# Where the first loads of a fused layer chain are issued: small loads ahead of x, the first tiles of x and the angles on ScalarE's queue

**Profiler page.** The page is one execution under the profiler, slowest core; times in us unless marked ns, Lnnn a source line. Parts: engine busy times, 40 slices in busy tenths (PEclk is TensorE's granted clock), DMA queues, the critical chain, the costliest instruction groups (busy, mean ns, idle before and its releaser), DMA issues.

```text
span 578.7 us, 17950 instructions
## 1 busy us (share of the span) xinstructions
PE 422.0 (73%) x5519; PEld 335.1 (58%) x5520; DVE 366.5 (63%) x1086; ACT 300.1 (52%) x532; POOL 325.9 (56%) x385
## 2 busy tenths in 40 slices
PE   0323242342999988999997058999999999999980
PEld 0212131232888877888886026767777767778750
DVE  0478888768344434444442368999889999856563
ACT  0441222211566655666664035576777888876760
POOL 3577766675677990600002788777768665333330
PEclk9999999999999999999998567999999999999996
DMA  6489777742355333222111111101100100000011
GB/s 161 86 260 169 146 140 139 141 99 78 98 127 131 88 75 79 72 68 63 58 51 35 48 42 29 36 22 25 25 21 25 41 12 20 21 3 20 4 35 36
DMA packets 119191, 40.92 MB, mean 71 GB/s; under 512 B 86702, under 2 KB 113186, under 8 KB 119138
## 3 DMA queue, kind: packets, MB, share of 16 engines
q1 hardware_dynamic: 113906, 29.43, 23.1%
q0 software_dynamic: 5232, 10.77, 6.6%
HBM read 27.90 MB, written 12.27 MB: 69 GB/s over the span
## 4 chain that ended last, share of the span: by engine, by line
PE 62%; DVE 16%; issue 7%; SPq 4%; POOL 4%; ACT 3%; DMA 2%; DVEq 1%; POOLq 0%; ACTq 0%
PE W L1459 12%; PE PS L1468 10%; PE W L1570 5%; PE W L1529 5%; PE W L1579 5%; PE W L1548 4%; PE PS L1387 3%; PE W L1538 3%; PE W L1493 3%; PE PS L1518 2%; DVE xn L942 2%; SPq L385 2%; PE PS L1452 2%; POOL ROOM L601 1%; PE W L1506 1%
## 5 line engine op out<-in xcount | busy, mean ns | idle before, releaser
L1459 PE MATMUL W<-EXP,hid 128*128 x568 | 81.7, 287 | 10.2 <-issue 6.5
L1146 DVE TENSOR_TENSOR hid<-PS,B1E 128x512 f32<-128x512 f32 x71 | 49.1, 691 | 60.2 <-PE PS L1468 43.2
L1459 PEld LDWEIGHTS W<-EXP,hid 128*128 128x128 f32 x568 | 69.5, 193 | 22.9 <-issue 21.9
L1468 PE MATMUL PS<-ROOM 128*128 128x128 f32 x568 | 77.6, 281 | 0.9 <-ACT ROOM L766 0.9
L556 POOL DMA_INDIRECT expert_in_rows<-ROOM,pos_g x64 | 63.9, 999 | 24.2 <-issue 18.8
L770 ACT ACTIVATE hid<-hid 128x512 f32<-128x512 f32 x71 | 44.7, 630 | 55.0 <-DVE hid L1146 54.4
L1468 PEld LDWEIGHTS PS<-ROOM 128*128 128x128 f32 x568 | 71.4, 197 | 1.6 <-issue 1.6
L774 ACT ACTIVATE ROOM<-EXP 128x512 f32 x72 | 45.3, 630 | 11.3 <-DVE eight_at L1108 4.2
L623 POOL TENSOR_TENSOR EXP<-EXP,mx 128x512 f32<-128x512 f32 x32 | 33.7, 1052 | 31.1 <-DVE mx L1221 30.8
L582 POOL TENSOR_TENSOR BIAS<-BIAS,ot x32 | 39.4, 1266 | 15.9 <-DMA BIAS<-fside_Bx16xSxS_dram 15.9
L1154 DVE TENSOR_TENSOR ROOM<-W,B2E 128x128 f32<-128x128 f32 x71 | 20.7, 291 | 36.5 <-PE W L1459 22.2
(11 more groups left out here) (282 smaller groups left out, 974.3 us busy)
## 6 DMA issues: line engine op xcount, KB each, us to landing
BIAS<-fside_Bx16xSxS_dram SPq DMA_DIRECT2D x128, 64.0 KB
ROOM<-expert_in_rows SPq DMA_DIRECT2D x71, 64.0 KB
expert_out_rows<-ROOM SPq DMA_DIRECT2D x71, 64.0 KB
EXP<-L_cond_exp_w_dram SPq DMA_DIRECT2D x1, 2048.0 KB, 9.3
out_dram<-ot SPq DMA_DIRECT2D x8, 256.0 KB, 2.3
expert_in_rows<-ROOM,pos_g POOLq DMA_INDIRECT x64
w<-L_cond_W_dram SPq DMA_DIRECT2D x2, 256.0 KB
B2E<-L_cond_exp_b_dram SPq DMA_DIRECT2D x1, 512.0 KB, 8.1
```

The lines of the kernel that those rows point to most:

```text
L1146: dve.tensor_tensor(hid[:, 0, 2 + c, :].rearrange("p (c n) -> p c n", c=FC), PS[:, c, :].rearrange("p (c n) -> p c n", c=FC), bc(B1E[:, ba ...
L1459: ins = pe.matmul(W[2 + c][:, 0:P], hid[:, 0, 2 + c, k * P:(k + 1) * P], W2E[:, bass.ds(last_expert, 1), k, :].rearrange("p o d -> p (o d) ...
L1468: ins = pe.matmul(PS[:, c, k * P:(k + 1) * P], w1_slot[c][:, k * P:(k + 1) * P], tile_inT[:, c, :], start=True, stop=True)
```

**Timings so far.**

| | before |
|---|---|
| median of three runs | 580.71 us (579.37 to 581.31) |
| profiled execution | 580.5 us |
| its span | 578.7 us |
| PE busy | 422.0 us (73%) |
| DVE busy | 366.5 us (63%) |
| ACT busy | 300.1 us (52%) |
| POOL busy | 325.9 us (56%) |

**Task.**

```python
# layer 0: style-conditioned norm, router, 8 experts, best two per row
h = layernorm(x) * ln_g + ln_b
h_norm = (h - h.mean(1)) * rsqrt(h.var(1) + 1e-08)          # over the 32 tokens
se = subj_emb[subject_ids]
hyp = relu(se @ hyp_w1 + hyp_b1) @ hyp_w2 + hyp_b2            # the style network
sty = relu(hyp @ sty_w1 + sty_b1) @ sty_w2 + sty_b2
gamma, beta = split(sty, 2)
h = h_norm * (softplus(gamma) + 1e-08)[:, None, :] + beta[:, None, :]
gates, idx = top_k(softmax(h @ router_w), 2)                  # normalised gates
x = x + sum over the two experts of gate * (relu(h @ w1[e] + b1[e]) @ w2[e] + b2[e])
# layer 1: features rotated by sin and cos of two angles per sequence (theta, phi)
# layer 2: attention of 16 heads with an additive bias (128 x 16 x 32 x 32), scale and
#          shift from sin/cos of a time step per sequence, then a feed-forward block
# layer 3: an adapter with one of 16 domain matrices per sequence, layernorm
```

**Modification.**

- SyncE issues the style network's 13 loads ahead of x (its group ids first, with a semaphore of their own; one load of 128 x 2 is split in two), then 28 of x's 32 tiles, then the five tables that GpSimd needs, then the rest.
- ScalarE issues x's first four tiles (group 0) and the seven loads of the angles, at its start.
- GpSimd waits for its five tables alone behind the angles, not for all the rest.
- VectorE measures group 0 (mean and variance) ahead of the style network's one-hot, and copies the embedding after normalising group 0. TensorE transposes group 0 ahead of the style network's later products; the embedding's product goes to another PSUM bank.
- ScalarE interleaves its steps of group 0 with the style network's, and takes group 1's square root and group 0's over time ahead of Exp and Ln.

```diff
@@ SyncE
-            for k, (dst, src) in enumerate(first):
+            sp.dma_start(ids[0:NS, :], on_all(a["itok_B_6_14"], NS)).then_inc(ld_ids, 16)
+            for dst, src in first:
                 sp.dma_start(dst, src, allow_slow_non_contiguous=True).then_inc(ld_first, 16)
-                if k == 5:
-                    sp.dma_start(X[:, :, :], x_view).then_inc(ld_x, 16)
-            for k, (dst, src) in enumerate(rest):
-                sp.dma_start(dst, src, allow_slow_non_contiguous=True).then_inc(ld_angles if k < N_ANGLES else ld_rest, 16)
+            sp.dma_start(X[:, GT:NT, :], x_view[:, GT:NT, :]).then_inc(ld_x, 16)
+            for dst, src in tabled:
+                sp.dma_start(dst, src, allow_slow_non_contiguous=True).then_inc(ld_tab, 16)
+            for dst, src in rest:
+                sp.dma_start(dst, src, allow_slow_non_contiguous=True).then_inc(ld_rest, 16)
@@ GpSimd
-            pool.wait_ge(ld_rest, 16 * (N_REST - N_ANGLES))
+            pool.wait_ge(ld_tab, 16 * 5)
@@ ScalarE
+            act.dma_start(X[:, 0:GT, :], x_view[:, 0:GT, :]).then_inc(ld_x0, 16)
...
+            for dst, src in angles:
+                act.dma_start(dst, src, allow_slow_non_contiguous=True).then_inc(ld_angles, 16)
...
-            act.wait_ge(ld_first, 16 * N_FIRST)
...
+            deviation(0)
+            act.wait_ge(ld_first, 16 * N_FIRST)
             act.wait_ge(pe_set, E_HYP1)
             step(act.activation(gammaT[:, :], W[0][:, 0:B], ACT.Relu, bias=hb[:, 0:1]))
-            deviation(0)
+            affine(0, 0)
             act.wait_ge(pe_set, E_HYP2)
...
             step(act.activation(idf[0:SQ, :], W[0][0:SQ, 0:B], ACT.Relu, bias=hb[0:SQ, 2:3]))
+            squares(0, 0)
...
             step(act.activation(sD[:, :], gammaT[:, :], ACT.Abs))
-            affine(0, 0)
-            squares(0, 0)
+            deviation(1)
+            deviation_over_time(0)
             act.wait_ge(act_set, 6)
             step(act.activation(sD[:, :], sD[:, :], ACT.Exp, scale=-1.0))
             act.wait_ge(act_set, 7)
             step(act.activation(sD[:, :], sD[:, :], ACT.Ln, bias=1.0))
-            deviation(1)
-            deviation_over_time(0)
             affine(1, 1)
@@ VectorE
-            dve.wait_ge(ld_first, 16 * N_FIRST)
-            dve.wait_ge(pool_set, P_SET)
...
+            dve.wait_ge(ld_x0, 16)
             measured(0)
+            dve.wait_ge(ld_ids, 16)
+            dve.wait_ge(pool_set, P_SET)
...
             normalised(0)
+            dve.wait_ge(pe_set, E_SE)
+            step(dve.tensor_copy(sD[0:SE, :], PS[0:SE, 3, 0:B]))
             centre(0, 0)
+            dve.wait_ge(ld_x, 16)
             measured(1)
             variance(0)
```

More of the change, by code:

```diff
@@ L201, in build @@
         W = [ctx.enter_context(nc.psum_tensor(f"W{i}", [P, 512], F32)) for i in range(4)]
-        ld_first = sem("ld_first"); ld_angles = sem("ld_angles"); ld_rest = sem("ld_rest"); ld_exp_b = sem("ld_exp_b"); ld_x = sem("ld_x"); ld_exp = sem("ld_exp"); ld_bias = sem("ld_bias"); ld_late = sem("ld_late"); ld_mask = sem("ld_mask")
+        ld_first = sem("ld_first"); ld_angles = sem("ld_angles"); ld_rest = sem("ld_rest"); ld_exp_b = sem("ld_exp_b"); ld_x0 = sem("ld_x0"); ld_x = sem("ld_x"); ld_ids = sem("ld_ids"); ld_tab = sem("ld_tab"); ld_exp = sem("ld_exp"); ld_bias = sem("ld_bias"); ld_late = sem("ld_late"); ld_mask = sem("ld_mask")
         st_wu = sem("st_wu"); ld_wsel = sem("ld_wsel"); out_done = [sem(f"out_done{i}") for i in range(2)]
@@ L353, in _ @@
             first = (
-                (ids[0:NS, :], on_all(a["itok_B_6_14"], NS)), (embw[:, :], a["L0_cond_subj_emb"]),
+                (embw[:, :], a["L0_cond_subj_emb"]),
                 (hypw1[:, :], a["L0_cond_hyp_w1"]), (hypw2[:, :], a["L0_cond_hyp_w2"]),
@@ L358, in _ @@
                 (hb[0:SQ, 2:3], col(a["L0_cond_sty_b1"])),
-                (hb[:, 3:5], a["L0_cond_sty_b2"].rearrange("(c p) -> p c", p=P)),
+                (hb[:, 3:4], col(a["L0_cond_sty_b2"][0:P])), (hb[:, 4:5], col(a["L0_cond_sty_b2"][P:2 * P])),
                 (ln_gb[:, 0:1], col(a["L0_cond_ln_g"])), (ln_gb[:, 1:2], col(a["L0_cond_ln_b"])),
@@ L362, in _ @@
             )
-            rest = (
[L364 to L368, removed]
+            tabled = (
+                (vecs[:, 0:NX], a["L3_cond_expert_b"].rearrange("e o -> o e")),
+                (emt[:, :], a["L3_cond_domain_emb"].rearrange("e o -> o e")),
+                (cols[:, 0:1], col(a["L2_cond_bq"])), (cols[:, 1:2], col(a["L2_cond_bk"])), (wv[:, :], a["L2_cond_Wv"]),
+            )
+            rest = (
                 (wada[:, :], a["L2_cond_W_ada"]), (bada[:, :], a["L2_cond_b_ada"].rearrange("(c p) -> p c", p=P)),
@@ L371, in _ @@
                 (exw[:, :, :], a["L3_cond_expert_W"].rearrange("e o a -> o e a")),
-                (vecs[:, 0:NX], a["L3_cond_expert_b"].rearrange("e o -> o e")),
-                (emt[:, :], a["L3_cond_domain_emb"].rearrange("e o -> o e")),
                 (upb[:, :], on_all(a["L3_cond_up_b"], NX + 2)),
-                (wq[:, :], a["L2_cond_Wq"]), (wk[:, :], a["L2_cond_Wk"]), (wv[:, :], a["L2_cond_Wv"]), (wo[:, :], a["L2_cond_Wo"]),
+                (wq[:, :], a["L2_cond_Wq"]), (wk[:, :], a["L2_cond_Wk"]), (wo[:, :], a["L2_cond_Wo"]),
                 (w1[:, :], a["L2_cond_W1"]), (w2[:, :, :], a["L2_cond_W2"].rearrange("(c p) d -> p c d", p=P)),
                 (b1[:, :], a["L2_cond_b1"].rearrange("(c p) -> p c", p=P)),
-                (cols[:, 0:1], col(a["L2_cond_bq"])), (cols[:, 1:2], col(a["L2_cond_bk"])), (cols[:, 2:3], col(a["L2_cond_bv"])),
+                (cols[:, 2:3], col(a["L2_cond_bv"])),
                 (cols[:, 3:4], col(a["L2_cond_g2"])), (cols[:, 4:5], col(a["L2_cond_beta2"])),
@@ L686, in step @@
                 ins.then_inc(act_set, 1)
+            act.dma_start(X[:, 0:GT, :], x_view[:, 0:GT, :]).then_inc(ld_x0, 16)
+            angles = (
+                (ids2[:, :], on_all(a["itok_B_34_63"])), (fq[:, :], a["freqs"][:, 0:1]), (ph[:, :], a["freqs"][:, 1:3]),
+                (ang[:, 0, :], a["condB_theta"].rearrange("(t b) -> b t", b=BT)),
+                (ang[:, 1, :], a["condB_phi"].rearrange("(t b) -> b t", b=BT)),
+                (ids3[:, :], on_all(a["itok_B_0_15"], NX + 2)),
+                (dom4[:, :], a["itok_B_0_15"].rearrange("(t b) -> b t", b=BT)),
+            )
+            assert len(angles) == N_ANGLES
+            for dst, src in angles:
+                act.dma_start(dst, src, allow_slow_non_contiguous=True).then_inc(ld_angles, 16)
             for sig in (a_row, e_w, e_in, e_relu):
                 sig.open(act)
-            act.wait_ge(ld_first, 16 * N_FIRST)
             def deviation(g):
@@ L945, in tile_of @@
                 return X[:, bass.ds(g * GT + s, 1), :].rearrange("p o d -> p (o d)")
-            dve.wait_ge(ld_x, 16)
             def measured(g):
@@ L1022, in place_rows @@
                 dve.tensor_copy(pos_g[:, c, :, :], posf[:, :, bass.ds(g * GT, GT)]).then_inc(idx_ready.sem, 1)
+            dve.wait_ge(ld_x0, 16)
             measured(0)
+            dve.wait_ge(ld_ids, 16)
+            dve.wait_ge(pool_set, P_SET)
+            step(dve.tensor_copy(dsf[:, :], desc[:, :]))
+            step(dve.tensor_copy(seq[:, :], seqi[:, :]))
+            step(dve.tensor_copy(regf[:, :], regi[:, :]))
+            step(dve.tensor_copy(base[:, :], regi[:, :]))
+            step(dve.tensor_copy(idf[0:NS, :], ids[0:NS, :]))
+            step(dve.tensor_scalar(onehot[:, :], idf[0:NS, :], iof[0:NS, :], None, ALU.is_equal))
+            assert n[0] == D_ONEHOT, n[0]
             normalised(0)
+            dve.wait_ge(pe_set, E_SE)
+            step(dve.tensor_copy(sD[0:SE, :], PS[0:SE, 3, 0:B]))
             centre(0, 0)
+            dve.wait_ge(ld_x, 16)
             measured(1)
@@ L1361, in _, with normalised @@
                 sig.open(pe)
+            def normalised(g):
+                for s in range(GT):
+                    hold(pe, a_xn, g, s + 1)
+                    ins = pe.transpose(W[3][:, s * P:(s + 1) * P], xn[:, s, :], ident[:, :])
+                ins.then_inc(a_T.sem, 1)
             pe.wait_ge(ld_first, 16 * N_FIRST)
@@ L1364, in _ @@
             pe.wait_ge(dve_set, D_ONEHOT)
-            mark(pe.matmul(W[3][0:SE, 0:B], embw[:, :], onehot[:, :], start=True, stop=True), E_SE)
+            mark(pe.matmul(PS[0:SE, 3, 0:B], embw[:, :], onehot[:, :], start=True, stop=True), E_SE)
+            normalised(0)
             pe.wait_ge(dve_set, D_ONEHOT + 1)
@@ L1374, in _ @@
             mark(pe.matmul(W[2][:, 0:B], styw2[:, D:2 * D], idf[0:SQ, :], start=True, stop=True), E_STY2)
[L1375 to L1380, removed]
             def styled(g):
@@ L1399, in count @@
                 ins.then_inc(a_pos.sem, 1)
-            normalised(0)
             normalised(1)
@@ L1411, in _ @@
             count(NG - 2)
-            pe.wait_ge(ld_rest, 16 * (N_REST - N_ANGLES))
+            pe.wait_ge(ld_rest, 16 * N_REST)
```

(2 more changed lines are left out.)

**Predicted.** The first 37 us, where gating waits for loads, were taken to bound, with VectorE's and GpSimd's chains nearly tied: about 10 us gained on both, less 1 for SyncE, written 580.7 - 9.2 = 571.5 us, between 568.5 and 575.5.

**After the run.** The kernel now needs 1.6% less time.

The changed kernel takes 571.08 us (median of 4 runs, 570.60 to 572.29) against 580.06 us of the kernel before in the same comparison: a ratio of 0.9844, 95% interval 0.9822 to 0.9867, which excludes 1: 9.0 us less. The profiled execution took 571.4 us, its span is 569.6 us instead of 578.7.

The account below looks back on a forecast made before the run.

Parts of the forecast that it names:

- That both chains have to move: Gating stage: VectorE's work and GpSimd's scatters pace the groups, nearly tied, so a gain needs both to start earlier.
- VectorE's chain, 10 us gained: Kernel start: group 1's statistics at 17.3 instead of 28.35 us, first router product near 27.2 instead of 37.22.
- GpSimd's chain, 10.5 us gained: Kernel start: GpSimd's angles start at about 8.3 instead of 18.83 us, no longer waiting for x's neighbours.
- One microsecond taken off for SyncE: Before the expert tiles: small loads and attention bias end only 3.5 us earlier, slack of some 5 us nearly used; 1 us off.
- The way to a slower kernel: Start and group loop: x's 28 tiles land 11 us later, square-root table reloaded each turn; 583 us, slower 0.03.

**Why the prediction came out right, and where it did not.**

The forecast was 571.5 us, and 571.08 us were measured. Its sum took 9.2 us off where its terms give 9 (580.7 - 9 = 571.7), and it started from 580.7 us where the kernel before took 580.06 us in the comparison; 9.0 us were gained. The main cause is that both chains of work which meet in the gating stage, VectorE's and GpSimd's, start earlier at once, as the first loads that each waits for no longer stand behind all of x on SyncE's queue. VectorE's chain reaches the first router product at 27.86 instead of 37.22 us (9.36 us), GpSimd its first scatter at 38.75 instead of 50.70 us (11.95 us), and the expert stage begins 9.09 us earlier (130.22 instead of 139.31 us). From the first transpose of the expert stage to the end the spans are alike: 578.7 - 141.37 = 437.3 us before, 569.6 - 132.22 = 437.4 us after, so nothing is given back later. That transpose, in the kernel before and in the changed one, follows the last step of VectorE's chain:

```profile
141.37 0.45 PE L1452 MATMUL PS<-ident_rw,ROOM 128*128 128x128 f32 x1 [7.95 <-DVE scaleT L1123]
...
132.22 0.44 PE L1465 MATMUL PS<-ident_rw,ROOM 128*128 128x128 f32 x1 [7.88 <-DVE scaleT L1136]
```

**That both chains have to move** was right, and it is shown. ScalarE copies each group's rows into one of two buffers, from which GpSimd scatters them. With the angles' loads alone put back behind x the kernel took 580.07 us, as before, though VectorE's chain reached the first router product as early as in the changed kernel: the third group's rows waited 9.44 us for the buffer that GpSimd's first scatters free. With the angles' part alone added to the kernel before it took 581.27 us: GpSimd sat idle 10.58 us until VectorE had the first group's row numbers.

**VectorE's chain, 10 us gained** was 0.6 us too much. The small loads were put at 7.5 us and ended at 8.09, so x's other 28 tiles were issued at 8.30 us, and group 1's statistics started at 17.97 instead of the forecast 17.3 us. The way from there to the first router product was forecast at 9.9 us, one more than before because Exp and Ln now follow two square roots, and took 9.89. With the roots put back behind Exp and Ln the product came 2.4 us earlier (25.43 us). That x's landing then bounds the start is what the chain of the changed kernel shows: 9.65 us of it is that one transfer.

**GpSimd's chain, 10.5 us gained** was right at its start (8.22 us, forecast 8.3). The 31.9 us from there to the first scatter became 30.5 us, so 11.95 us were gained in all. VectorE's is the later chain by a little: when it was made 2.4 us earlier still, by putting the square roots back behind Exp and Ln, the third group's rows waited 1.85 us for GpSimd, whose first scatter stood 0.88 us later there, and the kernel took 570.86 us, the same within its interval.

**One microsecond taken off for SyncE** is the step that failed. The forecast had SyncE's small loads, and with them its attention bias, end only 3.5 us earlier, with its slack nearly used up. The bias began only 2.2 us earlier (47.44 instead of 49.62 us), but its 96 transfers took 66.9 instead of 71.4 us, so it ended at 114.3 us (47.44 + 66.86) instead of 121.0. Why they were faster no run shows; in the four kernels of the experiments they took 64.0 to 69.2 us. SyncE then waited for VectorE's list ends (`pads`), zeroed them, and waited for GpSimd's scatters to land before it loaded expert tiles. The two waits (us in total, times, longest), the first pair in the kernel before, the second in the changed kernel:

```profile
SPq L412 <- DVE pads L1067: 4.3, 1, 4.3
SPq L419 <- DMA expert_in_rows<-ROOM,pos_g: 2.2, 1, 2.2
...
SPq L412 <- DVE pads L1080: 2.0, 1, 2.0
SPq L419 <- DMA expert_in_rows<-ROOM,pos_g: 1.5, 1, 1.5
```

So the zeroing, which the forecast named as what the expert tiles wait for, did not end last in either kernel, and in the changed one the bias could by this count have ended 2.0 + 1.5 = 3.5 us later: this bound cost nothing. The lost microsecond came from elsewhere: 0.66 us in front of the first router product (27.86 instead of 27.2), and 0.27 us between there and the expert stage, mostly from the second group to the third (12.11 us between their products instead of 11.91). That these add up to nearly the microsecond taken off for SyncE is luck.

**The way to a slower kernel** named two things. x's 28 tiles did not land 11 us later than counted: group 1's statistics, which wait for them, started 0.7 us later. The square-root table is indeed loaded again in each of the loop's three turns, and each turn has a second load ahead of a square: six loads of 1.28 us between 27 and 80 us that the kernel before did not have. They cost nothing that shows. The first of these roots has its table loaded at 30.69 us and is done by 32.2 us, and VectorE takes it up at 34.86, when its own work is done:

```profile
30.69 1.28 ACT L705 ACT_TABLE_LOAD   x1
31.99 0.21 ACT L705 ACTIVATE rstd<-ve 128x4 f32<-128x4 f32 x1
...
34.86 0.17 DVE L954 RECIPROCAL rstd<-rstd 128x4 f32<-128x4 f32 x1
```

Without these loads (the roots behind Exp and Ln) the kernel was no faster beyond its interval.

On the second queue: the first load behind x took SyncE 4.54 us to issue in the changed kernel, where a small load takes 0.43, and in the kernel before GpSimd's angles stood in that line. The Trainium skill, page "DMA: Bandwidth & Descriptors", section "Issuing engines are not separate DMA queues", says that starting transfers on several engines saves only the time in which the sequencer starts them, which it calls usually small. The traces agree that issue time is saved, and show that it need not be small: the seven angle loads were issued from 1.27 to 4.57 us on ScalarE's queue and, put back behind x on SyncE's, from 9.13 to 16.51 us, and GpSimd began on them at 8.22 and at 19.56 us.

**What to carry to other kernels.**

When two engines' chains meet at a handshake (here a buffer that one fills and the other frees), look for the second chain before moving the first: in this kernel either half alone was worth nothing that could be measured, and only both together brought 9 us. At the start of a kernel, order the loads by who needs them first, and give what a second engine needs first to a second queue. Small loads ahead of a large one on the same queue are part of what was gained here, though no run shows that order's share alone. Follow a load's reader in program order too: an early load brings nothing if its reader stands behind a wait for a later one.

**What the runs showed of the hardware.**

- The load behind a large one pays for it at issue. Behind x (2 MB, or 28/32 of it) SyncE's next small load took several microseconds to issue: 5.91 us for the pair in the kernel before, 5.24 us for one with x whole behind the small loads, and 4.54 us for one behind 28/32 of x, against 0.43 us for the load of the 4.54 us when other loads stood between it and x (with the angles put back behind x).
- Table loads of ScalarE in the first 120 us: 7 in the kernel before, 11 in the changed kernel, 6 with the square roots behind Exp and Ln, each 1.28 us. The count did not order the times. The Trainium skill, page "ScalarE: Activation LUTs", section "What ACT_TABLE_LOAD costs", gives 1283 ns for the load, which the trace matches, and 1380 ns more for a drain; here Exp's load stands at 20.75 us, right behind the square root before it (20.52 + 0.22), and Exp itself at 22.05 us, so this switch cost 1.3 us in all, and the measurement decides here.
- GpSimd's scatters are recorded 1.27 us apart, so the sixteen of the first two groups take 20.3 us where no wait falls between them. In the program GpSimd comes to free the first group's buffer only behind all sixteen. With the angles put back behind x, ScalarE's copy into that buffer started at 63.03 us, 11.8 us after the first scatter (51.27), when nine were recorded; the sixteenth is recorded at 70.72 us. So GpSimd's queue ran ahead of the spans in its records there, and what a scatter blocks is better read from the engine that waits.
